# ScalarE writes the attention mask into the score banks ahead of the score matmuls

### Which function is being tuned?

```python
# cross attention: mask over the context's tokens, one row per sequence
scores = jnp.einsum('bhtd,bhsd->bhts', q, k) / scale          # 16 heads of 128
scores = jnp.where(mask, scores, -jnp.inf)
attn = jnp.nan_to_num(jax.nn.softmax(scores, axis=-1), nan=0.0)
out = jnp.einsum('bhts,bhsd->bhtd', attn, v)
...
# self attention: causal mask, the same for all sequences and heads
scores = jnp.einsum('bhqd,bhkd->bhqk', q, k) / np.sqrt(DH)
causal = jnp.tril(jnp.ones((S, S), dtype=bool))
scores = jnp.where(causal, scores, jnp.finfo(jnp.float32).min)
attn = jax.nn.softmax(scores, axis=-1)
o = jnp.einsum('bhqk,bhkd->bhqd', attn, v)
```

### What does the change do?

For every tile but a phase's first, ScalarE writes the mask into the two score banks, once VectorE has read the tile before out of them, between its two pairs of U copies. The first score matmul then accumulates onto what it finds. The causal mask is held on all 128 partitions instead of 64 (one more constant is loaded), and the mask row is staged once.

```diff
-        mask_row = sb("mask_row", [P, 2, P], BF16)
+        mask_row = sb("mask_row", [P, P], BF16)
...
-        causal_f = diag[0:S, 1, 0:S]
+        causal_f = diag[:, 1, 0:S]
...
-        N_CONSTS = 21 * 16
+        N_CONSTS = 22 * 16
...
-            for dst, src in ((causal_f, causal), (cos_t[0:RD], rope[0, :, 0:S]), (cos_t[RD:P], rope[0, :, 0:S]),
+            for dst, src in ((causal_f[0:S], causal), (causal_f[S:P], causal),
+                             (cos_t[0:RD], rope[0, :, 0:S]), (cos_t[RD:P], rope[0, :, 0:S]),
...
@@ scores (TensorE)
                 if ph == CROSS:
                     pe.wait_ge(s["proj_ev"], PROJ[ph] * (g + 1))
                     pe.wait_ge(s["cT"], g + 1)
-                    pe.wait_ge(s["mask_st"], n + 1)
+                    if is_first(n):
+                        pe.wait_ge(s["mask_st"], 1)
...
                 for b in range(2):
-                    need(pe, s["shifted"], 2 * n + b - 1)
                     dst, tok = b_score[b], base + b * S
-                    if ph == CROSS:
-                        mm(pairs_of(dst[:]), first_row[:], mask_row[:, t % 2, b * S:(b + 1) * S]
+                    if not is_first(n):
+
+                        pe.wait_ge(s["seeded"], 2 * n + b - 1)
+                    elif ph == CROSS:
+                        mm(pairs_of(dst[:]), first_row[:], mask_row[:, b * S:(b + 1) * S]
                            .unsqueeze(1).to_broadcast([P, NPAIR, S]), start=True, stop=False)
                     else:
                         mm(pairs_of(dst[:]), eye2_b[:].rearrange("p a c -> p (a c)"),
...
@@ ScalarE
-            def stage_mask(n, slot):
-
-                s = att[CROSS]
+            def stage_first_mask():
+                nc.scalar.activation(mask_row[:], mask_all[:, 0:P], ACT.Copy, scale=-MASKED, bias=MASKED
+                                     ).then_inc(att[CROSS]["mask_st"], 1)
+
+            def seed_scores(ph, n):
+
+                s = att[ph]
                 if is_there(n, TILES):
-                    need(act, s["score_ps"], 2 * (n - 1))
-                    nc.scalar.activation(mask_row[:, slot, :], mask_all[:, bass.ds(n * P, P)], ACT.Copy,
-                                         scale=-MASKED, bias=MASKED).then_inc(s["mask_st"], 1)
+                    for b in range(2):
+                        act.wait_ge(s["shifted"], 2 * (n - 1) + b + 1)
+                        dst = pairs_of(b_score[b][:])
+                        if ph == CROSS:
+                            last = nc.scalar.activation(
+                                dst, mask_all[:, bass.ds(n * P + b * S, S)].unsqueeze(1).to_broadcast([P, NPAIR, S]),
+                                ACT.Copy, scale=-MASKED, bias=MASKED)
+                        else:
+                            last = copy(dst, causal_b[:].unsqueeze(1).to_broadcast([P, NPAIR, S]))
+                        last.then_inc(s["seeded"], 1)
...
-                if ph == CROSS:
-                    stage_mask(n + 2, t % 2)
...
                     u_high(ph, n, 0)
+                    seed_scores(ph, n + 2)
                     u_high(ph, n, 1)
...
                 u_high(ph, n, 0)
+                seed_scores(ph, n + 2)
                 u_high(ph, n, 1)
...
-                    stage_mask(0, 0)
-                    stage_mask(1, 1)
+                    stage_first_mask()
...
+                seed_scores(ph, 1)
                 for t in range(STEPS):
                     step(ph, 0, t)
...
-                nc.vector.memset(causal_b[S:P], 0.0)
...
-                nc.vector.tensor_copy(causal_b[0:S], causal_f)
+                nc.vector.tensor_copy(causal_b[:], causal_f)
```

More of the change, by code:

```diff
@@ L218, in build @@
         BOTH = ["x_in0", "x_in1", "r_in0", "r_in1", "sum_st0", "sum_st1", "norm_rows", "hT_ps", "hT_hi",
-                "hT_lo", "proj_ps", "proj_ev", "score_ps", "row_max", "shifted", "expd", "row_sum", "probs",
+                "hT_lo", "proj_ps", "proj_ev", "seeded", "score_ps", "row_max", "shifted", "expd", "row_sum", "probs",
                 "pT_ps", "pT_hi", "pT_lo", "pv_ps", "u_hi", "u_lo", "out_ps", "tail"]
```

### Where does the old version spend its time?

One profiled execution on the slowest core, in us unless ns is written; L12 is line 12 of the kernel. 1 busy time (PEld: TensorE's weight loads), 2 busy tenths in 40 slices (PEclk: granted clock), 3 DMA queues, 4 the chain that ended last, 5 costly groups with the idle time before them and its releaser, 6 DMA issues.

```text
span 1807.4 us, 35363 instructions
## 1 busy us (share of the span) xinstructions
PE 1732.8 (96%) x12177; PEld 1560.3 (86%) x12177; DVE 1271.2 (70%) x3001; ACT 736.9 (41%) x1542; POOL 643.7 (36%) x504
## 2 busy tenths in 40 slices
PE   7999999999999998899999999999999999999998
PEld 6888988889889878798898988898989987887887
DVE  4567777677777676667766666776666687876776
ACT  4444443434434353333343334443333444444443
POOL 0111111111111116444444454444455416655665
PEclk9999999999999998999999999999999999999999
DMA  5000101001001041111111111111111131121100
GB/s 170 1 27 27 42 26 37 27 26 41 26 26 38 19 157 36 40 43 48 48 38 46 36 45 46 33 45 38 44 46 46 33 112 50 36 71 36 35 13 24
DMA packets 102371, 80.41 MB, mean 44 GB/s; under 512 B 9617, under 2 KB 100885, under 8 KB 101781
## 3 DMA queue, kind: packets, MB, share of 16 engines
q1 hardware_dynamic: 102292, 79.41, 15.2%
HBM read 41.62 MB, written 16.78 MB: 32 GB/s over the span
## 4 chain that ended last, share of the span: by engine, by line
PE 82%; DVE 10%; issue 3%; ACT 2%; DMA 1%; POOL 1%; SPq 1%; DVEq 0%; POOLq 0%; ACTq 0%
PE b_proj L509 28%; PE b_out L509 19%; PE b_score L509 18%; PE b_pv L509 10%; PE b_pv L745 3%; PE b_misc L509 2%; DVE keys L1522 2%; DVE U L1285 1%; PE b_misc L587 1%; DVE keys L1508 1%; DVE summed L1434 1%; ACT prob L1056 1%; DVE qT L1688 1%; DMA xin<-in_x_dram 1%; ACT k_sq L1022 0%
## 5 line engine op out<-in xcount | busy, mean ns | idle before, releaser
L509 PE MATMUL b_proj<-hT,weights 128*128 128x256 f32 x3456 | 433.9, 285 | 11.6 <-DVE keys L1508 11.5
L509 PEld LDWEIGHTS b_proj<-hT,weights 128*128 128x128 f32 x3456 | 421.3, 192 | 14.5 <-issue 14.1
L509 PE MATMUL b_out<-weights,U 128*128 128x512 f32 (+1 forms) x2048 | 394.9, 346 | 3.3 <-DVE summed L1435 3.3
L509 PEld LDWEIGHTS b_out<-weights,U 128*128 128x128 f32 x2048 | 313.4, 189 | 75.5 <-issue 16.0
L1751 POOL TENSOR_TENSOR prob<-prob,sm 128x512 f32<-128x512 f32 x128 | 141.6, 1127 | 576.1 <-DVE sm L1405 384.6
L509 PEld LDWEIGHTS b_score<-keys,qT 128*128 128x128 f32 x2048 | 248.1, 192 | 4.4
L509 PE MATMUL b_score<-keys,qT 128*128 128x64 f32 (+1 forms) x2048 | 245.9, 273 | 0.0
L1285 DVE TENSOR_TENSOR U<-b_pv,U 128x512 fp32r<-128x512 f32 x256 | 164.3, 683 | 89.1 <-ACT U L959 88.6
L959 ACT ACTIVATE U<-b_pv 128x512 fp32r<-128x512 f32 x256 | 140.1, 596 | 205.0 <-PE b_pv L509 204.1
L959 ACT ACTIVATE qT<-b_proj,norm_w 128x256 f32<-128x256 f32 x256 | 107.5, 471 | 141.0 <-PE b_proj L509 141.0
L509 PE MATMUL b_pv<-PT,V 64*128 64x256 f32 (+1 forms) x1152 | 154.5, 338 | 6.9 <-DVE U L1285 4.0
(11 more groups left out here) (164 smaller groups left out, 2384.9 us busy)
## 6 DMA issues: line engine op xcount, KB each, us to landing
mask_rot<-qT SPq DMA_DIRECT2D x256, 64.0 KB, 2.0
xin<-in_x_dram SPq DMA_DIRECT2D x16, 256.0 KB, 2.8
res<-in_x_dram SPq DMA_DIRECT2D x16, 256.0 KB, 2.8
x_scratch<-summed SPq DMA_DIRECT2D x32, 128.0 KB, 2.1
y_scratch<-ln_out SPq DMA_DIRECT2D x32, 128.0 KB, 2.0
xin<-y_scratch SPq DMA_DIRECT2D x16, 256.0 KB, 2.7
res<-y_scratch SPq DMA_DIRECT2D x16, 256.0 KB, 2.7
mask_rot<-keys SPq DMA_DIRECT2D x64, 64.0 KB, 2.0
```

The source lines that it names most:

```text
L509: return nc.tensor.matmul(dst, lhsT, rhs, start=start, stop=stop, skip_group_check=True)
```

### What were the times without the change?

| | |
|---|---|
| median of 3 runs | 1811.28 us |
| the profiled execution | 1809.52 us, span 1807.4 us |
| TensorE matmuls busy | 1732.8 us, 96% |
| TensorE weight loads busy | 1560.3 us, 86% |
| VectorE busy | 1271.2 us, 70% |
| ScalarE busy | 736.9 us, 41% |
| GpSimd busy | 643.7 us, 36% |
| granted TensorE clock | 0.992 of full speed |

### What was predicted before the run?

TensorE was taken to set the pace, busy 1732.8 of 1807.4 us. Removing 124 mask matmuls saves 27.3 us, less 2 to 3 us for waits and phase starts: 1811.3 - 25 = 1786 us, range 1780 to 1796.

### What happened to the run time?

Faster: a run takes 1.3% less time than it did.

The changed kernel takes 1786.43 us (median of 4 runs, 1785.94 to 1786.73) against 1811.05 us (median of 4) before: 24.6 us less, ratio 0.9866 with the 95% interval 0.9849 to 0.9883.

A forecast was written before the change was run, and what follows sets the result against it.

The forecast's parts named there:

- The price of a mask matmul: Opening of each score bank, both phases: a mask matmul costs TensorE 0.22 us, read from starts, not its 379 ns record.
- The sum: TensorE in both phases: 124 of 128 mask matmuls go, 124 x 0.22 = 27.3 us, all on the path.
- The 2 to 3 us taken off for waits that do not shrink: TensorE's fixed waits, such as 0.37 us for VectorE's sum before the output matmuls, plus phase starts: gain about 25 us.
- The start: Start of each phase: included with the unshrinking waits in the 2 to 3 us taken off the gain.
- The ScalarE writes are free: Between the U copy pairs: 124 writes, about 0.6 us each, fit idle gaps of 2.83 and 3.63 us; no new wait ends last.
- The other side: Seeds well over 1.4 us overrun ScalarE's 2.8 us gap; TensorE waits 0.8 us in 62 steps: 1834 us; slower 0.04.

### Why was the prediction right, and where its steps missed?

The prediction said 1786 us (1780 to 1796); 1786.43 us was measured. The main cause is the one it named: TensorE sets the pace of both attention phases, and 124 matmuls that did nothing but write a mask left it. With the mask matmuls alone put back and the ScalarE writes kept, the kernel took 1807.92 us where the kernel before, timed beside it on one chip, took 1809.35. By the traces 0.35 us a tile came back in the cross phase and 0.43 in the self phase, 24 us over the tiles of both, beside the 24.6 us that the change gained.

That the time came out within half a microsecond is in part luck. Two steps missed by about the same: the matmuls were priced some 2 us too high, and 2 to 3 us were taken off for waits that take nothing off. And three kernels without the mask matmuls, with the same time per tile as the change, gained only 19.8 to 22.2 us against the 1809.35.

- **The price of a mask matmul, 0.22 us, from the distance of starts.** Right for the self phase (3.92 us to 3.49 for a tile's scores, 0.215 each), too high for the cross phase (3.87 to 3.50, 0.185 each). The 379 ns of its own record would have given 47 us for the 124. The distance itself was the same in both phases, 0.216 us. What differs is the step behind it: after a mask matmul the second score matmul followed the first by 0.056 us in the cross phase, whose matmuls have 64 columns, and by 0.109 us in the self phase, whose matmuls have 128. All further ones come every 0.112 us in both phases, as the weight loads do. So a cross tile makes up 0.056 us behind each mask matmul, and without them it makes up about that once (a step of 0.058 us) instead of twice. Reading this as the weight loads setting the pace of the short matmuls fits these starts but had no run of its own. The Trainium skill ("TensorE: Matmul & The Clock Gate", section "Back-to-back issue gap") says that in a stream of weight loads and matmuls the spacing is set by both; its formula for an isolated matmul of 512 columns gives 216 ns. The trace agrees with the first, as 64 and 128 columns have the same spacing of 0.112 us, and with the second by the 0.216 us from a mask matmul to the next start.
- **The sum.** 124 x 0.22 = 27.3 us was the count. By the whole tiles it is 31 x (0.39 + 0.43) = 25.4 us, and 24.6 was measured. So the mis-sized term is the cross phase's price: 62 x (0.22 - 0.185) = 2.2 us.
- **The 2 to 3 us taken off for waits that do not shrink.** This step failed, though the size came out right. Waits that keep their length take nothing off a gain: TensorE's waits for VectorE's sum before the output matmuls are 3.3 us in total before and after, those for the keys 11.5 and 11.5, and the time still falls by what the matmuls cost. What was short of 27.3 us was mostly the matmuls' price.
- **The start.** The 2 to 3 us were taken off for the start of each phase as well, without a mechanism. In the profiled execution of the change the first 96 projection matmuls took 13.24 us instead of 11.74. The granted clock averages 0.88 of full speed from 38 to 52 us there, against 1.00 before, so for a part of it the engine ran at 1.2 GHz instead of 2.4. That is 1.5 us of the difference between the 23.4 us that the span fell by and the 25.4 by the tiles. It does not come from the missing mask matmuls: with them put back the same 96 took 13.26 us, at 0.88 too. Whether anything else in the change brings it about is open.
- **The ScalarE writes are free.** Right. A write's record is 0.61 us long and two take 1.12 (0.6 and 1.2 were reckoned). With neither writes nor mask matmuls the kernel took 1788.80 us and the same time per tile as the change (18.68 and 24.45 us against 18.68 and 24.44). ScalarE ends the two writes 8 us before TensorE takes up the banks in the self phase. ScalarE's idle time before the second pair of U copies fell from 2.83 to 1.82 us in the cross phase and from 3.63 to 2.62 in the self phase.
- **The other side: writes of over 1.4 us each overrun the gap, 1834 us.** Not reached. Writes cut into eight pieces each, 2.39 us a tile, cost nothing (1787.11 us), and moved ahead of both pairs of copies, where they delay the first pair by 0.7 us, they cost nothing per tile either (18.69 and 24.45 us). The reckoning took a late ScalarE copy to be a late TensorE; for the first pair that is untrue, since 3.0 us of output matmuls of the tile before stand between. For the second pair it was not tested, as no run overran the gap.

### What carries over to other kernels?

Price a matmul in a busy stream by the distance from its start to the next one, not by its record. Then look at the starts behind it: where they come closer than the stream's usual spacing, the matmul is worth a little less than its own distance (here 0.056 us less for one of the two in a cross tile). Where TensorE sets the pace, work that only prepares a PSUM bank can go to an engine that idles, if the bank is free well before TensorE asks for it (here 8 us). Here the length of the writes did not matter, 1.12 or 2.39 us, while they fitted into the wait that they stand in. A wait that another engine imposes and that keeps its length is not to be taken off a gain.

Each phase's first tile keeps its mask matmuls, so every element of a score bank has been written by a matmul before ScalarE first writes it. This has a reason outside the times. The Trainium skill ("PSUM — Partial Sum Buffer", section "The four PSUM rules") says that an accumulating matmul adds only where an earlier matmul has marked the element as written, and that writes of ScalarE neither set nor clear the mark. No run here shows what a bank without such a matmul would do.

### What did the runs show that was not expected?

- Small ScalarE writes overlap: 128x64 pieces have a record of 0.22 us (207 to 238 ns) and start 0.15 us apart (16 in 2.39 us). Eight pieces of a bank cost about 1.2 us instead of 0.56, not eight times 0.22.
- A mask matmul of 512 bf16 columns cost 0.185 us on average ahead of score matmuls of 64 columns and 0.215 us ahead of those of 128, though it starts 0.216 us ahead of the next matmul in both. The f32 score matmuls come every 0.112 us whether they have 64 or 128 columns.
- Medians of kernels that agree within 0.01 us a tile lay 2.5 us apart on one chip (1787.11 to 1789.59).
